# One queue for the first loads, conv2's weights expanded ahead of c1, warm-up products on a program constant

## The edit

`pa` is loaded first on SyncE's queue, ahead of x, and not on ScalarE's. conv1's block-diagonal weights are laid out on the host and come in `pa` (128 columns where 32 stood), so VectorE's memset and two copies for `w1bd` go. The warm-up products and the load of ScalarE's table read a constant that the program sets up anyway, a column of ones broadcast, and wait for nothing; there are ten in place of nine. All six expansions of conv2's weights stand ahead of c1. ScalarE makes c1_h's shifted copy before it rounds `w2t`. The residual is two products of 256 columns in place of one of 512.

```diff
-WARM_START, ... = 9, ...
+WARM_START, ... = 10, ...
-        warm = sb("warm", [P, HALF], bf16)
+        warm_w, warm_x = (nc.const_aps.tensor(1.0, (P, n), bf16) for n in (P, HALF))
-        w1bd = sb("w1bd", [P, KT * 96])
+        w1bd = pa[:, A_W1:A_MASK]
...
         @block.sync
+            sp.dma_start(pa[:, :], pack_a).then_inc(pa_in, 16)
             for k in range(KT):
                 sp.dma_start(x_sb[:, k, :], x[ms(k), :]).then_inc(x_in[k], 16)
...
         @block.gpsimd
-            nc.gpsimd.memset(warm[:, :], 0.0).then_inc(warm_zero, 1)
...
         @block.scalar
-            act.dma_start(pa[:, :], pack_a).then_inc(pa_in, 16)
-            act.wait_ge(warm_zero, 1)
-            nc.scalar.activation(table_load[:, :], warm[:, 0:1], ACT.Exp)
+            nc.scalar.activation(table_load[:, :], warm_w[:, 0:1], ACT.Exp)
...
+            act.wait_ge(pad_zero, 4)
+            shifted(c1_h, c1h_ready, 2, c1h2_ready)
             act.wait_ge(w2t_in, 16)
             nc.scalar.copy(w2_h[:, :, :], w2t_sb[:, :, :]).then_inc(w2h_ready, 1)
-            act.wait_ge(pad_zero, 4)
-            shifted(c1_h, c1h_ready, 2, c1h2_ready)
             shifted(c1_l, c1l_ready, 1, c1l2_ready)
...
         # VectorE
-            nc.vector.memset(w1bd[:, :], 0.0).then_inc(w1_zero, 1)
...
-            nc.vector.tensor_copy(w1v[0:MID, :, 0:OC], w1c[0:MID]).then_inc(w1_ready, 1)
-            nc.vector.tensor_copy(w1v[MID:P, :, OC:2 * OC], w1c[MID:P]).then_inc(w1_ready, 1)
...
-            high_blocks = expand(w2bd_h, w2c_h[:, :])
-            for _ in range(2):
-                next(high_blocks).then_inc(w2bdh_ready, 1)
+            for i in expand(w2bd_h, w2c_h[:, :]):
+                i.then_inc(w2bdh_ready, 1)
             low(w2c_l[:, :], w2c, w2c_h[:, :]).then_inc(w2cl_ready, 1)
...
-            low_blocks = expand(w2bd_l, w2c_l[:, :])
-            for _ in range(2):
-                next(low_blocks).then_inc(w2bdl_ready, 1)
+            for i in expand(w2bd_l, w2c_l[:, :]):
+                i.then_inc(w2bdl_ready, 1)
...
-            next(high_blocks).then_inc(w2bdh_ready, 1)
-            next(low_blocks).then_inc(w2bdl_ready, 1)
...
         # TensorE
-            pe.wait_ge(warm_zero, 1)
             keep_warm(WARM_START, WARM_BANK[0])
-            pe.wait_ge(w1_ready, 2)
-            for k in range(KT):
+            pe.wait_ge(pa_in, 16)
+            def conv1(k):
                 pe.wait_ge(x_in[k], 16)
                 ...
+            def residual(c):
+                mm(ps[:, CONV3, qs(c)], ident[:, :], x_sb[:, 0, qs(c)], start=(c == 0), stop=False, skip_group_check=True)
+            conv1(0)
+            conv1(1)
             pe.wait_ge(id_ready, 1)
-            mm(bank(CONV3), ident[:, :], x_sb[:, 0, hs(0)], start=True, stop=False, skip_group_check=True)
+            residual(0)
+            residual(1)
             keep_warm(WARM_CONV1, WARM_BANK[0])
```

More of the change, by code:

```diff
@@ L36 @@
 ALPHA2 = [(2.0 * GAMMA) ** o / math.factorial(o) * BETA for o in range(ORDER + 1)]
-A_W1, A_MASK, A_W2 = 0, KT * OC, KT * OC + MC * MC
+A_W1, A_MASK, A_W2 = 0, KT * MID, KT * MID + MC * MC
 A_W3 = A_W2 + TAPS * OC
@@ L43 @@
 B_COLS = B_VEC + 4 * KT
-WARM_START, WARM_CONV1, WARM_GRAM, WARM_BN, WARM_Z3 = 9, 1, 3, 5, 6
+WARM_START, WARM_CONV1, WARM_GRAM, WARM_BN, WARM_Z3 = 10, 1, 3, 5, 6
 def build(nc, x, pack_a, pack_b, w2t, wz2t, w3t, wz3t, out):
@@ L214, in build @@
         WARM_BANK = (5, 1, 3)
-        w1c = pa[:, A_W1:A_W1 + KT * OC].rearrange("p (k o) -> p k o", k=KT)
+        w1bd = pa[:, A_W1:A_MASK]
         maskc = pa[:, A_MASK:A_MASK + MC * MC]
@@ L242, in build @@
             sem(s) for s in ("pa_in", "pb_in", "w2t_in", "wz2_in", "w3t_in", "wz3_in"))
[L243 to L246, removed]
+        mask_step, id_ready, bm_ready, bms_ready, const_ready = (
+            sem(s) for s in ("mask_step", "id_ready", "bm_ready", "bms_ready", "const_ready"))
+        w2ch_ready, w2cl_ready, w2bdh_ready, w2bdl_ready, w3_ready = (
+            sem(s) for s in ("w2ch_ready", "w2cl_ready", "w2bdh_ready", "w2bdl_ready", "w3_ready"))
         w2h_ready, w2l_ready, w3h_ready, w3l_ready = (sem(s) for s in ("w2h_ready", "w2l_ready", "w3h_ready", "w3l_ready"))
@@ L640, in _ @@
                 nc.vector.tensor_copy(bm8s[:, b * G:(b + 1) * G], bm8[:, (1 - b) * G:(2 - b) * G]).then_inc(bms_ready, 1)
-            w1v = w1bd[:, :].rearrange("p (k s) -> p k s", k=KT)
-            dve.wait_ge(w1_zero, 1)
             dve.wait_ge(pa_in, 16)
-            nc.vector.tensor_copy(w1v[0:MID, :, 0:OC], w1c[0:MID]).then_inc(w1_ready, 1)
-            nc.vector.tensor_copy(w1v[MID:P, :, OC:2 * OC], w1c[MID:P]).then_inc(w1_ready, 1)
             dve.wait_ge(w2ch_ready, 1)
             dve.wait_ge(bms_ready, 3)
-            high_blocks = expand(w2bd_h, w2c_h[:, :])
-            for _ in range(2):
-                next(high_blocks).then_inc(w2bdh_ready, 1)
+            for i in expand(w2bd_h, w2c_h[:, :]):
+                i.then_inc(w2bdh_ready, 1)
             low(w2c_l[:, :], w2c, w2c_h[:, :]).then_inc(w2cl_ready, 1)
             dve.wait_ge(w2cl_ready, 1)
-            low_blocks = expand(w2bd_l, w2c_l[:, :])
-            for _ in range(2):
-                next(low_blocks).then_inc(w2bdl_ready, 1)
+            for i in expand(w2bd_l, w2c_l[:, :]):
+                i.then_inc(w2bdl_ready, 1)
             m_rows = m_full[:, :].rearrange("p (r c) -> p r c", c=SIDE)
@@ L929, in keep_warm @@
                 for _ in range(n):
-                    mm(bank(b), warm[:, 0:P], warm[:, :], start=True, stop=True)
-            pe.wait_ge(warm_zero, 1)
+                    mm(bank(b), warm_w, warm_x, start=True, stop=True)
             keep_warm(WARM_START, WARM_BANK[0])
-            pe.wait_ge(w1_ready, 2)
-            for k in range(KT):
+            pe.wait_ge(pa_in, 16)
+            def conv1(k):
                 pe.wait_ge(x_in[k], 16)
@@ L1274 @@
     w1 = arr(L0_conv_w1).reshape(G, OC, MID).transpose(0, 2, 1).reshape(KT, P, OC).transpose(1, 0, 2).reshape(P, KT * OC)
+    w1bd = np.zeros((2, MID, KT, MID), w1.dtype)
+    for k in range(KT):
+        for b in range(2):
+            o = OC * (2 * k + b)
+            w1bd[b, :, k, o:o + OC] = w1.reshape(2, MID, KT, OC)[b, :, k]
+    w1bd = w1bd.reshape(P, KT * MID)
     w2 = arr(L0_conv_w2).reshape(G, OC, OC, TAP, TAP).transpose(0, 2, 3, 4, 1).reshape(MID, TAP, TAP * OC)
@@ L1280 @@
     mask = np.repeat(arr(L0_conv_mask).reshape(G, MC * MC), OC, axis=0)
-    pack_a = np.concatenate([w1, twice(mask), w2, twice(w3)], axis=1)
+    pack_a = np.concatenate([w1bd, twice(mask), w2, twice(w3)], axis=1)
     wd = arr(L1_conv_W_down)
```

## The computation

```python
def _L0_conv_ref(x, mask, w1, w2, w3):
    ...
    m1 = _expand_mask(mask, c, H, W)            # 8x8 blocks per group, spread to 32x32
    out = x * m1
    out = jax.nn.relu(_gconv(out, w1, 0))       # 256 -> 64 channels, 4 groups, 1x1
    m2 = _expand_mask(mask, out.shape[1], H, W)
    out = out * m2
    out = jax.nn.relu(_gconv(out, w2, 1))       # 64 -> 64 channels, 4 groups, 3x3
    out = out * m2
    out = _gconv(out, w3, 0)                    # 64 -> 256 channels, 4 groups, 1x1
    out = out + residual
    return jax.nn.relu(out)
```

## The kernel as it stood

| | before |
|---|---|
| time, median of 3 runs (lowest to highest) | 91.62 us (91.58 to 91.94) |
| the profiled execution's own time | 91.88 us |
| its span | 89.9 us |
| busy: TensorE / weight load | 81.8 us (91%) / 62.9 us (70%) |
| busy: VectorE / ScalarE / GpSimd | 65.7 (73%) / 51.8 (58%) / 32.1 us (36%) |
| chain that ended last | PE 77%, DVE 8%, DMA 5%, ACT 3% |

### Profiler output for the unedited kernel

One profiled execution on the slowest core, in us unless ns is written; L12 is line 12 of the kernel. 1 busy time (PEld: TensorE's weight loads), 2 busy tenths in 40 slices (PEclk: granted clock), 3 DMA queues, 4 the chain that ended last, 5 costly groups with the idle time before them and its releaser, 6 DMA issues.

```text
span 89.9 us, 1344 instructions
## 1 busy us (share of the span) xinstructions
PE 81.8 (91%) x452; PEld 62.9 (70%) x452; DVE 65.7 (73%) x155; ACT 51.8 (58%) x97; POOL 32.1 (36%) x48
## 2 busy tenths in 40 slices
PE   3989999999999989999999999999998999999400
PEld 1323857687488868889899999999847888488200
DVE  5767983994695883997477588856899979694930
ACT  4253260994358579996985869700037537796620
POOL 6912356697208006804787725000040000002240
PEclk9999999999999999999999999999999999999985
DMA  2899000000000000000000000000000000000183
GB/s 36 323 396 322 0 0 0 0 0 0 0 4 7 0 0 0 0 0 0 7 4 0 0 0 0 0 7 0 0 0 0 0 0 0 0 0 0 58 299 113
DMA packets 2278, 3.54 MB, mean 39 GB/s; under 512 B 224, under 2 KB 1760, under 8 KB 2272
## 3 DMA queue, kind: packets, MB, share of 16 engines
q1 hardware_dynamic: 2128, 3.31, 10.3%
q10 hardware_dynamic: 144, 0.16, 0.7%
HBM read 2.42 MB, written 1.05 MB: 39 GB/s over the span
## 4 chain that ended last, share of the span: by engine, by line
PE 77%; DVE 8%; DMA 5%; ACT 3%; issue 1%; POOL 1%; ACTq 0%; DVEq 0%
PE ps L1127 13%; PE ps L1206 10%; PE ps L1109 8%; PE ps L1094 7%; PE ps L950 6%; DMA pa<-in_pack_a 5%; PE ps L1086 4%; PE ps L993 3%; PE ps L994 3%; PE ps L999 3%; PE ps L1252 2%; PE ps L983 2%; PE ps L939 2%; PE ps L1041 2%; DVE bn_st L795 2%; PE ps L930 2%
## 5 line engine op out<-in xcount | busy, mean ns | idle before, releaser
L746 DVE TENSOR_REDUCE nmx<-ps 128x1 f32<-128x1024 f32 x8 | 9.8, 1223 | 5.5 <-PE ps L1094 5.4
L524 ACT CAST et_h<-ps 128x512 fp32r<-128x512 f32 x16 | 8.6, 590 | 3.4 <-PE ps L1109 2.9
L630 DVE TENSOR_TENSOR et_l<-ps,et_h 128x512 fp32r<-128x512 f32 x16 | 10.2, 683 | 0.4 <-ACT et_h L524 0.4
L518 ACT ACTIVATE ex<-ps,nmx 128x1024 f32<-128x1024 f32 x8 | 9.1, 1133 | 1.7 <-DVE nmx L746 1.7
L930 PE MATMUL ps<-warm 128*128 128x512 bf16 x24 | 7.8, 467 | 1.4 <-POOL warm L342 1.4
L1109 PE MATMUL ps<-ident,ex 128*128 128x128 f32 x64 | 8.4, 274 | 0.0
L1109 PEld LDWEIGHTS ps<-ident,ex 128*128 128x128 f32 x64 | 7.3, 141 | 1.0 <-issue 0.2
L422 POOL TENSOR_TENSOR v<-x_sb,z 128x512 f32<-128x512 f32 x4 | 5.2, 1308 | 5.1 <-ACT x_sb L530 5.0
L1086 PE MATMUL ps<-p_h,t_h 128*128 128x512 f32 x16 | 6.6, 414 | 0.3 <-ACT ex L518 0.3
L1094 PE MATMUL ps<-p_l,t_h 128*128 128x512 f32 x16 | 6.3, 393 | 0.0
L1094 PE MATMUL ps<-p_h,t_l 128*128 128x512 f32 x16 | 6.3, 391 | 0.0
(11 more groups left out here) (204 smaller groups left out, 207.2 us busy)
## 6 DMA issues: line engine op xcount, KB each, us to landing
x_sb<-in_x SPq DMA_DIRECT2D x2, 512.0 KB, 4.4
out<-z SPq DMA_DIRECT2D x4, 128.0 KB, 2.0
out<-z SPq DMA_DIRECT2D x2, 256.0 KB, 2.5
w2t_sb<-in_w2t SPq DMA_DIRECT2D x1, 384.0 KB, 5.5
w3t_sb<-in_w3t SPq DMA_DIRECT2D x1, 384.0 KB, 5.8
pb<-in_pack_b SPq DMA_DIRECT2D x1, 164.0 KB, 4.9
pa<-in_pack_a ACTq DMA_DIRECT2D x1, 152.0 KB, 4.2
wz_sb<-in_wz2t SPq DMA_DIRECT2D x1, 128.0 KB, 5.3
```

The source lines that it names most:

```text
L518: nc.scalar.activation(ex[:, i % 2, :], pair(SCORE[i]), ACT.Exp, bias=nmx[:, i:i + 1], accum_out=rsum[:, i:i + 1]).then_inc(ex_done, 1)
L524: nc.scalar.copy(et_h[:, b * HT:(b + 1) * HT, ms(i)], bank(TRANS + b).rearrange("p (j n) -> p j n", j=HT)).then_inc(eth_ready, 1)
L630: return nc.vector.tensor_tensor(dst, src, as32(high), ALU.subtract)
L746: nc.vector.tensor_reduce(nmx[:, i:i + 1], pair(SCORE[i]), axis=AX.X, op=ALU.max, negate=True).then_inc(mx_done, 1)
```

## Timing with the edit

Run time went up by 0.8%.

| | before | after |
|---|---|---|
| time, median of 10 runs (lowest to highest) | 92.03 us (91.58 to 92.61) | 92.66 us (92.36 to 93.57) |
| the profiled execution's own time | 91.88 us | 92.59 us |
| its span | 89.9 us | 90.5 us |
| busy: TensorE / VectorE | 81.8 / 65.7 us | 83.0 / 64.8 us |

The kernel became slower: the ratio is 1.008, with a 95% interval of 1.005 to 1.011. The forecast was 91.35 us, in a range of 90.8 to 91.9. It started from 91.62 us for the kernel before, the median of its first three runs; over ten runs that kernel stands at 92.03. A ratio here is taken over all runs that count and is not the quotient of the two medians; some executions of the experiments fell into a slower state, which the ratios leave out and the medians and ranges keep.

The account below looks back on a forecast made before the run. TensorE was taken as nearly gap-free from 5.54 us until the second layer, so only conv1's end counted: near 7.25 in place of 7.48, 0.2 to 0.25 us won. From 91.62 us before, the forecast was 91.35 us, range 90.8 to 91.9.

Parts of the forecast that it names:

- the forecast of the second tile's landing: x's second tile, issued one place later and behind a larger pa, should land near 6.25 us; conv1's second half waits for it.
- The first tile: x's first tile, whose load took 4.0 us before, should land near 5.1 us; it or the warm-up releases conv1's first half.
- pa, at the head of the queue, lands near 3.5 us: Load of pa: near 3.5 us in place of 5.01, with no copies needed behind it for conv1.
- Ten warm-up products end near 5.3: TensorE before conv1: ten products from about 1.0 end near 5.3 us, so conv1's first half starts then and not at 5.54.
- conv1's first half takes half of the 1.94 us that all of conv1 took before: conv1 on TensorE: first half from 5.3 us; half of conv1's 1.94 us behind 6.3 ends it near 7.25, before 7.48.
- VectorE ends all six expansions near 7.0: VectorE ahead of c1: six expansions take 3.5 us, from 3.5 to about 7.0, just ahead of conv1's end.
- What VectorE saves behind conv1 buys nothing: After conv1: the time VectorE saves later gains nothing, as TensorE was busy there.
- The rest shifts as a whole: Everything after the first stage moves together with conv1's end, forecast 0.2 to 0.25 us earlier.
- The way to a slower kernel: pa after 4.5 us or second tile after 6.8: c1 reached half a microsecond late, 92.1 us; slower by over 0.5%: chance 0.12.

## Looking back

### Why the prediction was wrong

The kernel became slower because pa, put ahead of x in one queue, made x's second tile land 1.5 us later (about 7.6 us in place of 6.1), and conv1's second half waited for it. In the kernel before that tile had 0.3 us to spare: it was there at 6.1, and TensorE was busy with the first half until the second began at 6.45. So conv1's end moved by 1.22 us and not by 1.5.

The step that failed is the forecast of the second tile's landing, 6.25 us. (The first tile was forecast near 5.1 and came at 5.0, 3.8 us from its issue.) In the kernel before, the second tile was issued at 1.22 and took 4.9 us, beside a pa on another queue. Its place behind pa put its issue at 1.69, so the old 4.9 us alone give 6.6; the forecast's 6.25 took 0.3 us off, as pa would no longer load beside x, and had no row for that. An estimate from 6.6, with the 1.08 us that the second half took, ends conv1 near 7.7, where it ended at 7.48 before: even at the old duration nothing would have been won. Behind pa the tile then took 5.9 us from its issue, 1.0 more than the 4.9.

With pa back on ScalarE's queue and all else as changed, the second tile's weights loaded at 6.32 us and the kernel took 91.69 us, 0.9963 of the time before (0.9937 to 0.9989); with nothing changed in the kernel before but pa (152 KB there) put first in x's queue, it took 1.0034 of it (1.0005 to 1.0063). Loads with no computing around them show the same: from issue to landing the second tile took 5.9 us in the median with pa ahead in its line (4.8 to 6.9), 4.9 with pa on the other queue, and 4.2 with nothing ahead of it.

The views of the two kernels' busy time by stretch show it from the side of the loads. In the stretch from 4 to 6 us of the kernel before (the last two columns are the share of the DMA's time and GB/s):

```profile
4.00:6.00 2.00, 1.70 (x6) 0.40 (x6) 0.83 (x4) 0.94 (x3) 0.89 (x2) 1.00 1.02 396
```

and of the kernel after:

```profile
4.00:6.00 2.00, 2.00 (x5) 0.44 (x5) 1.97 (x7) 0.60 (x1) 0.53 (x1) 1.00 0.90 281
```

The engines of the DMA were 90% busy and moved 281 GB/s in place of 396: their packets took longer. By the trace's records of single packets, most of x's 256 packets of 4,096 bytes took 159 ns in both kernels, but of those that began behind 3.0 us 38 took over 200 ns after the change, and 3 before. It is the long ones that set the kernels apart: behind 3.0 us the longest took 842 ns after the change and 722 to 862 in three other kernels with pa ahead of x, against 485 in the kernel before and 204 to 362 in three others with pa or a tile of x on the other queue. Their number alone does not tell: of the loads with no computing, 25 to 38 packets of 256 took over 200 ns with nothing ahead of x, and 29 to 48 with pa ahead; the longest took 0.40 to 0.67 and 0.57 to 1.59 us.

The delay is uneven too: thirteen of the second tile's sixteen parts had landed by 6.3 us, the last three at 7.2, 7.4 and 7.6 (before: all sixteen between 5.8 and 6.1). The Trainium skill, "DMA: Bandwidth & Descriptors", section "Why a DMA increments its semaphore by 16 and not by 1", says that a transfer's parts run on up to 16 engines that finish independently, and that only the full count means that the data is there; the sixteen landings of this trace agree, and three of them cost 1.3 us. The loads with no computing show the same: half of the second tile's parts had landed 4.0 to 4.8 us from its issue with pa ahead, and 4.6 to 4.8 with pa on the other queue, but the last landed after 4.8 to 6.9 and 4.8 to 5.1. Counted from its issue, then, pa ahead delays the last few parts, and not the tile as a whole.

The other steps, one by one:

- pa, at the head of the queue, lands near 3.5 us: right, ScalarE read it at 3.34.
- Ten warm-up products end near 5.3: right, 0.83 + 4.43 = 5.26. Alone in the kernel before, the new warm-up gave 0.9959 of the time (0.9934 to 0.9984).
- conv1's first half takes half of the 1.94 us that all of conv1 took before: wrong, it took 1.87. Its products took up to 1,116 ns, near twice the 592 ns of before, TensorE's lower level (1.2 and not 2.4 GHz). It cost nothing here, as it ended at 7.06, before the tile came; but with a tile at 6.25 it alone would have put conv1's end near 8.0 us (an estimate: 7.06 and the 0.97 of a fast half). The column of the granted clock says 1.00 in both stretches, so the products' own times have to be read; the trace's first record of the granted clock stands at 6.8 us after the change and at 5.0 before. The cause isn't settled: the first half was as slow with the nine products on a zeroed tile in the changed kernel (1.94 us), and conv1 as fast as ever with the ten new ones in the kernel before. In eight profiled executions, one of each kernel, that first record came at 5.0, 5.8 and 7.1 us with the nine products and at 5.1 to 6.8 with the ten, so it may be chance.
- VectorE ends all six expansions near 7.0, ahead of conv1: right, 6.19.
- What VectorE saves behind conv1 buys nothing: nearly right. conv2 no longer waits for the low part of c1, but waits 0.15 us for GpSimd's copy, 0.90 us long; in sum 0.22 us came back.
- The rest shifts as a whole: right, 1.00 us right behind conv2 and at VectorE's last addition.
- The way to a slower kernel was named (a second tile after 6.8 us) but priced at half a microsecond; conv1's end moved by 1.22.

What stays open: why a load ahead makes some of x's packets stall was not shown, nor how much the 48 KB that pa gained add. The changed kernel with a pa of 152 KB, first in the queue still and with VectorE building conv1's blocks, took 1.0014 of the time before (0.9981 to 1.0046), and loads with no computing gave 5.5 us in place of 6.0; the same kernel with pa padded to 200 KB, at 1.0029 (0.9986 to 1.0072), decided nothing.

### What to carry to other kernels

Don't price a load in a new place in a queue by what it took in the old one, and count its later issue too. Take the load that the path ends on, and give it the head of its queue, with smaller ones on the other queue or behind it. (The other queue was tried in the kernel. Behind x was tried with the loads alone, and here conv1 needs pa as well.) When a change moves several loads, loop the loads alone in one program; seven or eight landings of each arrangement settled here what single profiles left to chance. A load that comes earlier is worth nothing if what stands next on the path comes later for it: look for the last landing that an engine waits for, not the first.

### What the runs showed of the hardware

- A load of 200 KB at the head of the queue costs the second of two tiles of 512 KB behind it more than its place: 5.9 us from that tile's own issue (4.8 to 6.9) against 4.2 (4.1 to 4.7) with nothing ahead. The Trainium skill, "DMA: Bandwidth & Descriptors", section "Rules for kernel authors", says of spreading loads over issuing engines for bandwidth that it doesn't help and only saves the time of issuing. Here the measurement decides otherwise for one case: the same 200 KB on the other queue let the second tile land after 4.9 us and not 6.0, 1.1 us sooner, where one issue takes 0.43. But one queue in the right order did better still for x, 4.2 us with pa behind it. Why the load ahead does this is not shown.
- The first product after the warm-up found TensorE at its lower level in some profiled executions and not in others (1.87 and 1.94 us after the change and with its warm-up alone taken back, 0.97 in the kernel before, for conv1's first four products), though TensorE had multiplied without a gap for 4.4 us in the first case.
